# Attention masks through 32x32 array tiles, and the first latent projections inside the causal slots

## The diff under test

`add_masks` replaces the identity matmuls: for each 32-column tile g of the array and each bank b, a 32x32 block of the identity in row tile (g + b) mod 4 streams the mask rows of that tile, so that the banks of one g use different row tiles. The masks are stored rolled by 32 b rows to fit, in 8 planes of 512 instead of 5. The bias of the latent mask, the layer norms, projections, lengths, products and turns of the first latent sequence, and the layer norm of the second, move from the latent stage into the causal stage's slots 23 to 35, and the latent loop starts at c = 0. Some buffers move to make room.

```diff
+            def add_masks(banks):
+                for g in range(G):
+                    for b, bank, m in banks:
+                        r = (g + b) % G
+                        put(bank[rows32(g), :], identb[rows32(r), rows32(r)], m[b][rows32(r), :], stop=False)
...
             def a_pair(u):
-                    for k in range(2):
-                        last = put(halfA[k], identb[:, :], hide, stop=False)
+                    add_masks([(k, halfA[k], hide) for k in range(2)])
...
             def pair(ph, u, causal, before):
-                    if causal:
-                        for k in range(2):
-                            put(halfA[k], identb[:, :], causal_q, stop=False)
...
-                    if causal:
-                        for k in range(2):
-                            put(halfB[k], identb[:, :], causal_k, stop=False)
+                if causal:
+                    add_masks([(k, halfA[k], causal_q) for k in range(2) if on_s]
+                              + [(2 + k, halfB[k], causal_k) for k in range(2) if on_t])
...
# TensorE, at the end of causal slot u (behind turn_max)
+            def first_latent(u):
+                if u == 26:
+                    pe_until.wait_ge("c_down", B)
+                    l_in(0)
+                if u == 28:
+                    pe_until.wait_ge("l_lcT", 2)
+                    pe_until.wait_ge("d_vz", B)
+                    put(M[0][:, :], lcT[0][:, 0, :], lwq[:, :]).then_inc(s_("l_qk"), 1)
+                    put(M[1][:, :], lcT[0][:, 0, :], lwkv[:, 0:INNER]).then_inc(s_("l_qk"), 1)
+                if u == 29:
+                    pe_until.wait_ge("l_sq", 1)
+                    put(M[0][:, :], lcT[0][:, 1, :], lwkv[:, 0:INNER]).then_inc(s_("l_qk"), 1)
+                if u == 30:
+                    pe_until.wait_ge("l_sq", 2)
+                    put(M[1][:, :], lcT[0][:, 0, :], lwkv[:, INNER:]).then_inc(s_("l_v"), 1)
+                if u == 31:
+                    pe_until.wait_ge("l_sq", 3)
+                    put(M[0][:, :], lcT[0][:, 1, :], lwkv[:, INNER:]).then_inc(s_("l_v"), 1)
+                if u == 33:
+                    pe_until.wait_ge("l_va", 1)
+                    pe_until.wait_ge("l_qkn", 1)
+                    l_turn(0, 0, 1)
+                if u == 34:
+                    pe_until.wait_ge("d_mTs", NU)
+                    pe_until.wait_ge("l_qkn", 2)
+                    l_turn(0, 1, 2)
+                    pe_until.wait_ge("l_va", 2)
+                    pe_until.wait_ge("l_qkn", 3)
+                    l_turn(0, 2, 0)
+                if u == 35:
+                    pe_until.wait_ge("l_qkT", 1)
+                    l_in(1)
...
             def latent_attention():
                 pe_until.wait_ge("d_x", B)
-                pe_until.wait_ge("d_vz", B)
-                pe_until.wait_ge("c_down", B)
-                for c in range(-2, B + 3):
+                pe_until.wait_ge("l_bias", 2)
+                for c in range(B + 3):
...
# ScalarE, at the end of causal slot u
-                nc.scalar.preload_act_table_set("exp_and_others")
+                nc.scalar.preload_act_table_set("natural_log_exp_and_others")
...
+                if u == 26:
+                    l_in(0)
+                if u == 28:
+                    l_raw(0, 0, 0)
+                    l_raw(0, 1, 1)
+                if u == 29:
+                    l_raw(0, 2, 0)
+                if u == 30:
+                    l_vals(0, 1, 1)
+                if u == 31:
+                    l_rsqrt(0)
+                    l_vals(0, 0, 0)
+                if u == 33:
+                    l_turned(0, 0, 1)
+                if u == 34:
+                    l_turned(0, 1, 2)
+                    l_turned(0, 2, 0)
+                if u == 35:
+                    l_in(1)
...
# GpSimd, in slot u
+                    if u in (24, 27):
+                        l_crs(u // 27)
+                    if u == 31:
+                        l_products(0)
...
# VectorE, at the end of slot u
+                    if u in (23, 26):
+                        l_cmom(u // 26)
+                    if u in (24, 27):
+                        l_cn(u // 27)
+                    if u == 30:
+                        l_lengths(0)
+                    if u == 33:
+                        l_bias()
```

More of the change, by code:

```diff
@@ L36 @@
         "minus_half"]
-WIDE = ["identb", "hide", "causal_q", "causal_k", "sel", "sel2"]
 def decoder(nc, x, ctx_in, mask, mask_t, sq_a, sq_x, sq_d, rows_a, rows_d, cols, ident_in, head_in, rope_in,
@@ L86, in decoder @@
         cos_sin, block1 = rope_sb[:, 0:4 * T], rope_sb[:, 4 * T:4 * T + 128]
[L87 to L90, removed]
+        wide_sb = sb("wide_sb", [128, 8, 512], bf16)
+        hide, causal_q, causal_k = ({b: wide_sb[:, i + b, :] for b in range(lo, lo + 2)}
+                                    for i, lo in ((0, 0), (2, 0), (2, 2)))
+        sel = wide_sb[:, 6, :].rearrange("p (i k) -> p i k", i=GH)
+        sel2 = wide_sb[:, 7, :].rearrange("p (i k) -> p i k", i=GH)
         ones = sb("ones", [128, 128])
@@ L126, in decoder @@
         rs = sb("rs", [128, B, 2])
-        n2, rlen, nt1, nt2 = (sb(n, [128, B * H]) for n in ("n2", "rlen", "nt1", "nt2"))
         lrow = sb("lrow", [128, 2, B, 128])
-        abT = many(6, "abT", [128, 3, T])
+        abT_all = sb("abT", [128, 6, 3, T])
+        abT = [abT_all[:, i, :, :] for i in range(6)]
         zz = many(2, "zz", [128, 2, GH, T])
@@ L168, in decoder @@
         flat_p = [t[:, :, :].rearrange("p h t -> p (h t)") for t in probs]
-        qks = flat_p[0][:, 0:3 * INNER].rearrange("p (k e) -> p k e", k=3)
+        qks = abT_all[:, :, :, :].rearrange("p c i t -> p (c i t)")[:, 0:3 * INNER].rearrange("p (k e) -> p k e", k=3)
         lprob = [flat_p[1][:, i * 1024:(i + 1) * 1024].rearrange("p (a c f q) -> p a c f q", a=2, c=2, f=2)
@@ L172, in decoder @@
         lqT = [flat_p[2][:, i * 512:(i + 1) * 512].rearrange("p (j t) -> p j t", j=4) for i in range(2)]
+        n2, rlen, nt1, nt2 = (flat_p[1][:, i * B * H:(i + 1) * B * H] for i in range(4))
         sqr = [flat_p[0][:, i * 512:(i + 1) * 512] for i in range(2)]
@@ L190, in decoder @@
         mask_row = sb("mask_row", [1, B * T], u8)
-        bias_row = sb("bias_row", [1, B, T], bf16)
+        bias_row = zz[0][0:1, :, :, :].rearrange("o i h t -> o (i h t)").bitcast(bf16).rearrange("o (b t) -> o b t", b=B)
         mask_col = sb("mask_col", [128, B], u8)
@@ L554, in causal_attention @@
                         turn_max("d", u + 1, ("b_h", G * CH))
+                    first_latent(u)
             def l_scores(c, v):
@@ L611, in l_turn, with l_in @@
                 last.then_inc(s_("l_t"), 1)
+            def l_in(t):
+                pe_until.wait_ge("d_ln", t + 1)
+                pe_until.wait_ge("l_cn", t + 1)
+                transpose(M[1][:, 0:T], xn_all[:, t, :], ident[:, :])
+                transpose(M[1][:, T:2 * T], cn[t % 2][:, :], ident[:, :]).then_inc(s_("l_in"), 1)
+            def first_latent(u):
[30 more added lines that the diff above has]
+                    l_in(1)
             def latent_attention():
@@ L687, in latent_attention @@
                         pe_until.wait_ge("l_qkT", 3 * n + 1 if nxt else 0)
[L688 to L691, removed]
+                        l_in(t)
             prologue()
@@ L818, in hidden_layer @@
                             .then_inc(s_("b_silu"), 1)
-                nc.scalar.preload_act_table_set("exp_and_others")
+                nc.scalar.preload_act_table_set("natural_log_exp_and_others")
             def causal_attention():
-                for u in range(-5, NU):
+                for u in range(-5, NU + 4):
                     if 0 <= u < NU:
@@ L881, in l_rsqrt, with l_in, first_latent @@
                 a(lr[:, :], lr[:, :], ACT.Exp, scale=-0.5).then_inc(s_("l_lr"), 1)
+            def l_in(t):
+                act_until.wait_ge("l_in", t + 1)
+                act_until.wait_ge("l_v", 2 * (t - 1))
+                a(lcT[t % 2][:, 0, :], M[1][:, 0:T], ACT.Identity, bias=COL["ln_l_b"], scale=COL["ln_l_w"])\
+                    .then_inc(s_("l_lcT"), 1)
+                a(lcT[t % 2][:, 1, :], M[1][:, T:2 * T], ACT.Identity, bias=COL["ln_x_b"], scale=COL["ln_x_w"])\
+                    .then_inc(s_("l_lcT"), 1)
+            def first_latent(u):
+                if u == 26:
+                    act_until.wait_ge("d_v", B - 1)
+                    l_in(0)
[10 more added lines that the diff above has]
+                if u == 33:
+                    act_until.wait_ge("d_pv", B)
+                    l_turned(0, 0, 1)
[4 more added lines that the diff above has]
+                    l_in(1)
             def latent_attention():
[L884 to L887, removed]
+                act_until.wait_ge("l_bias", 2)
+                for c in range(B + 3):
                     on, nxt, prev = 0 <= c < B, 0 <= c + 1 < B, 0 <= c - 1 < B
@@ L1075, in causal_attention, with l_crs, l_products @@
```

(57 more changed lines are left out.)

## The computation

```python
x = x + L0_attn(layernorm(x))               # 16 heads of 8; mask j <= i; fitness-weighted softmax
x = x + L0_xattn(layernorm(x), ctx, ctx)    # 16 heads, rotary
x = x + L0_ffn(layernorm(x))                # fake-quantised int8
x = x + L1_attn(layernorm(x))               # causal softmax attention, 16 heads of 8
x = x + L1_xattn(ctx, layernorm(x), mask)   # latent attention, 8 heads of 64, q and k normalised
x = x + L1_ffn(x)                           # fp6 fake-quantised linear layer

def L1_xattn(x, latents, mask):
    x, latents = layer_norm(x) * ln_x_w + ln_x_b, layer_norm(latents) * ln_l_w + ln_l_b
    q = latents @ Wq
    k, v = split(concat([x, latents]) @ Wkv)
    q, k = l2norm(q) * q_scale, l2norm(k) * k_scale
    sim = where(full_mask, q @ k.T * 8, -max)
    return layer_norm(softmax(sim) @ v @ Wo)
```

## Where the time went without the edit

| | |
|---|---|
| time before, median of 3 | 878.55 us (878.38 to 878.92) |
| the profiled execution: time, span | 879.52 us, 877.8 us |
| TensorE matmul busy | 724.8 us (83%) |
| VectorE busy | 612.9 us (70%) |
| ScalarE busy | 375.2 us (43%) |
| GpSimd busy | 366.9 us (42%) |
| chain that ended last, by engine | PE 67%, DVE 16%, issue 6%, POOL 5%, ACT 4% |

### Its profile

One profiled execution on the slowest core, in us unless ns is written; L12 is line 12 of the kernel. 1 busy time (PEld: TensorE's weight loads), 2 busy tenths in 40 slices (PEclk: granted clock), 3 DMA queues, 4 the chain that ended last, 5 costly groups with the idle time before them and its releaser, 6 DMA issues.

```text
span 877.8 us, 20108 instructions
## 1 busy us (share of the span) xinstructions
PE 724.8 (83%) x7904; PEld 469.3 (53%) x7948; DVE 612.9 (70%) x1455; ACT 375.2 (43%) x724; POOL 366.9 (42%) x571
## 2 busy tenths in 40 slices
PE   3399999977999965288998985999999989999984
PEld 3245665545666642145555552566666666665663
DVE  5757999964999976447777652467776777677654
ACT  1246556412444425023333333455555555555530
POOL 7216666534454425755664312133223322333220
PEclk9999999977999995579999996999999999999995
DMA  8000000000000000000000000000000000000000
GB/s 273 2 1 3 3 2 1 3 2 1 3 1 3 2 1 1 0 1 2 2 2 2 2 1 1 1 1 4 4 5 7 4 4 4 4 4 5 4 7 6
DMA packets 8640, 8.36 MB, mean 10 GB/s; under 512 B 1186, under 2 KB 7266, under 8 KB 8547
## 3 DMA queue, kind: packets, MB, share of 16 engines
q1 hardware_dynamic: 8546, 7.08, 2.6%
HBM read 6.03 MB, written 1.05 MB: 8 GB/s over the span
## 4 chain that ended last, share of the span: by engine, by line
PE 67%; DVE 16%; issue 6%; POOL 5%; ACT 4%; DMA 0%; SPq 0%; ACTq 0%; POOLq 0%; DVEq 0%
PE sA L270 20%; PE M L270 17%; PE OB L270 16%; PE sB L270 9%; DVE mx L1298 3%; DVE lmx L1399 2%; PE M L610 2%; DVE mm_hl L1305 1%; ACT lrow L874 1%; PE M L633 1%; DVE big L1273 1%; DVE rden L1242 1%; DVE big L1356 1%; DVE hmax L1359 1%; POOL rs L954 1%
## 5 line engine op out<-in xcount | busy, mean ns | idle before, releaser
L1298 DVE TENSOR_REDUCE mx<-sA 128x8 f32<-128x1024 f32 x64 | 78.2, 1222 | 49.9 <-PE sA L270 48.5
L781 ACT ACTIVATE probs<-sB 128x1024 f32<-128x1024 f32 x64 | 65.5, 1024 | 96.5 <-PE sB L270 96.5
L1095 POOL TENSOR_TENSOR big<-big,lr 128x512 f32<-128x512 f32 x48 | 48.7, 1042 | 90.3 <-ACT lr L881 90.3
L950 POOL TENSOR_SCALAR rs<-mom 128x1 f32<-128x1 f32 (+1 forms) x100 | 19.6, 196 | 145.2 <-DVE mom L1154 138.2
L270 PE MATMUL sA<-zz,qk 32*128 32x512 f32 x256 | 76.2, 669 | 3.3 <-POOL zz L1012 3.3
L270 PE MATMUL sB<-zz,qk 32*128 32x512 f32 x256 | 74.8, 658 | 0.0
L1012 POOL TENSOR_TENSOR zz<-qk,head_sb 128x512 f32<-128x512 f32 x64 | 65.2, 1040 | 16.8 <-ACT qk L836 15.5
L270 PE MATMUL M<-lwkv,xcT 128*128 128x512 f32 x128 | 70.6, 637 | 0.3 <-ACT probs L855 0.3
L954 POOL TENSOR_TENSOR rs<-rs,col_sb 128x1 f32<-128x1 f32 (+1 forms) x100 | 56.8, 568 | 8.3
L270 PE MATMUL OB<-probs,vz 128*32 128x128 f32 x1536 | 52.4, 278 | 5.1 <-DVE oT L1244 3.7
L1242 DVE RECIPROCAL rden<-OB 128x128 f32<-128x128 f32 x48 | 45.8, 954 | 10.6 <-PE OB L270 10.4
(11 more groups left out here) (279 smaller groups left out, 1811.3 us busy)
## 6 DMA issues: line engine op xcount, KB each, us to landing
x_res<-x_dram SPq DMA_DIRECT2D x4, 256.0 KB, 3.1
out_dram<-x_res SPq DMA_DIRECT2D x16, 64.0 KB, 1.5
wide_sb<-wide_in_dram SPq DMA_DIRECT2D x1, 640.0 KB, 4.9
lwkv<-l_wkv_dram SPq DMA_DIRECT2D x1, 512.0 KB
sqx_sb<-sq_x_dram SPq DMA_DIRECT2D x1, 384.0 KB, 5.2
rope_sb<-rope_in_dram SPq DMA_DIRECT2D x1, 320.0 KB, 6.6
sqd_sb<-sq_d_dram SPq DMA_DIRECT2D x1, 256.0 KB
lwq<-l_wq_dram SPq DMA_DIRECT2D x1, 256.0 KB
```

What stands on the lines that cost most here:

```text
L781: a(half_of(probs[c % 3], u), sB[:, :].rearrange("p (h t) -> p h t", t=T), ACT.Exp, scale=SCALE)\
L1095: p.tensor_tensor(qkn[n % 2][:, k, :].rearrange("p (h e) -> p h e", e=LD), qkr[n % 2][:, k, :].rearrange("p (h e) -> p h e", e=LD), spanne ...
L1298: v.tensor_reduce(mx[hf][:, :], sA[:, :].rearrange("p (h t) -> p h t", t=T), AX.X, ALU.max)\
```

## On the chip

New time over old: 0.9723, so faster.

The changed kernel takes 854.10 us (median of 3, 851.40 to 857.57) against 878.55 us (878.38 to 878.92): 0.9723 of the time before, 95% interval 0.9690 to 0.9755. That is 24.45 us less.

What follows compares the result with a forecast made beforehand. The prediction took TensorE to set the causal stage's pace, with VectorE nearly full in the first attention. Terms: -11 (causal masks) -2 (first attention) -18 (join) +6.5 (slots) = -24.5 us, giving 854 us, range 843 to 866.

Steps and rivals of the forecast that it cites:

- The mask time in a causal slot falls by 0.35 us: Causal slots, TensorE: sixteen 32x32 masks issued in 0.54 us instead of 0.96 us of masks; overlapping, they free 0.35 us a slot.
- The estimate of 34 ns for each: Causal slots: each small mask's load and matmul take about 34 ns, from value sums needing 1.08 us for 32 instructions.
- the feared other way: Small masks don't overlap, about 0.1 us each: +20 us causal, some 8 us first attention, 895 us in all; slower 0.06.
- VectorE has slack, so all of it comes back, 11 us: Causal stage: in 32 slots VectorE has slack, so the 0.35 us freed in each counts fully, about -11 us.
- The first attention gains 2 us: First attention: eight small masks a slot, VectorE nearly full, idling 0.43 us in two slots of about 8 us; -2 us.
- The join brings 18 us and the pieces cost 6.5 us in the slots: Causal to latent stage: the nearly 21 us hole shrinks, -18 us; projections, transposes and waiting lengthen the causal slots, +6.5 us.
- 1.2 us was forecast: End of the causal stage: the last residual is delayed about 1.2 us by the mask bias ahead of it on VectorE.
- the 2.5 us that was forecast: Behind the last causal residual: three turns of keys and queries and their copies remain, 2.5 us in all.
- the 11.5 us forecast: Net of the join: -18 us between the stages and +6.5 us in the causal slots, -11.5 us.
- the 13 us forecast: Both mask terms together: about -11 us in the causal slots and -2 us in the first attention.

## Looking back

### Why the prediction came out as it did

The forecast was 854 us and the kernel takes 854.10 us, but that the sum met the time is luck: its errors cancel. **The main cause of the gain is the join of the two stages**: with the first latent sequence's preparation in the last causal slots, and the masks as they were, the kernel took 0.9841 of the time before (13.9 us less), and in the traces the time from the last causal maximum to the first latent scores fell from 30.1 us to 12.6 us. The 32x32 masks alone took it to 0.9899 (8.9 us less).

- *The mask time in a causal slot falls by 0.35 us.* Too cautious: it fell by 0.59 us, from 0.96 to 0.37 us, since sixteen masks start within about 0.05 us. The estimate of 34 ns for each, taken from the value sums, was ten times too long, and the feared other way, masks one after the other for 1.6 us, is out.
- *VectorE has slack, so all of it comes back, 11 us.* This step failed. VectorE had slack while the masks were long (8.9 us of waiting for scores in 55 us), but with shorter masks it became the engine that is waited for: two slots went from 8.97 to 8.62 us, 0.35 us kept of 1.18 us. The reason is a hold: GpSimd's products (2.04 us) now cover both VectorE's cast and its subtraction of the maxima, which take 0.52 and 0.96 us, where before the products' end met the cast alone (0.46 us) and the subtraction took 0.17 us. TensorE waits 0.78 us for them. It was shown by moving the products ahead by one step in the changed kernel: the two instructions took 0.17 us each, two slots 7.85 us instead of 8.61 us, so that 1.12 of the 1.18 us came back. For the whole kernel that move brought no gain clear of the scatter (ratio 0.9660, interval 0.9600 to 0.9721, against 0.9723, 0.9690 to 0.9755). The same move with the old masks changed nothing (ratio 1.0003). Only in the last slots, without that overlap, all of the freed time was kept (7.76 us for two). In total the causal stage gave 8.8 us in the trace, of the forecast's 11 us: the mask time freed was under-sized and the share that comes back over-sized.
- *The first attention gains 2 us.* It gained nothing: its two-slot period is 8.06 us before and after. The masks there stand ahead of a wait for VectorE, and the scores still wait 0.31 us for it with the small masks. That VectorE idles 0.43 us was no room for a gain; it waits there for scores that have themselves waited for VectorE.
- *The join brings 18 us and the pieces cost 6.5 us in the slots.* Right in mechanism, wrong in both sizes. Ahead of the last maximum only 3.4 us were paid, 3.0 us of it in the last three slots: two of the five projections stand behind that maximum, in the time that was a hole. The last residual came 2.8 us later behind the last maximum than before, where 1.2 us was forecast: the mask bias takes those 1.21 us, VectorE waits another 0.98 us for the deviation, from which the latent products keep GpSimd, and the head output ahead of both comes 0.96 us later; 0.33 us of waiting for TensorE is gone. But the 20.7 us between residual and first latent scores shrank to 0.35 us, not to the 2.5 us that was forecast, because the turns were done before the residual ended and the last copy 0.20 us after it. Nor did TensorE mostly wait in the old gap: between 527 and 547 us its matmuls were busy 10.5 of 20 us. Another 2.1 us, which the forecast had not counted, came in the first latent sequence: from its scores to its shift it took 7.8 us and now 5.7 us. Eight score matmuls that took 2.08 us take 1.13 us; the granted clock over them was 0.50 (1.2 GHz), behind 2.60 us without a matmul, and is 1.00 (2.4 GHz).

By the rows the join thus nets 20.4 - 3.4 - 2.8 + 2.1 = 16.3 us, more than the 11.5 us forecast, and the masks 8.8 us, less than the 13 us forecast. The two errors cancel. The spans of the two profiled executions, before and after, differ by 28.2 us; the rest of that, some 3 us, lies in the stages ahead of the causal one. Whether the change brought it stays open: the first causal maximum stood at 376.46 us before, at 373.42 us in the changed kernel, and at 381.62 us in the kernel with the products moved ahead (same masks). The mean granted clock between 180 and 220 us goes with it: 0.70, 0.83 and 0.57. Why it differs was not tried.

### What to carry to other kernels

Time freed on the engine that sets the pace comes back only as far as the next loop lets it: before counting it once for every slot, follow the other engines' chain through a slot as if it came earlier, and ask which of their instructions will now overlap. A preparation that stands alone between two stages can be spread over the last slots of the stage before; here its price was about the busy time of what it added ahead of the last critical instruction, three projections of 1.02 us and 3.0 us paid. A sum that meets the time is no proof of its terms: each half timed alone shows which of them hold.

### What the runs showed of the hardware

Sixteen 32x32 bf16 masks of 512 columns, four to a bank in four banks, took 0.37 us from the first to the next matmul, where four 128x128 ones took 0.96 us.

An instruction of VectorE on 128x8 numbers can take 0.96 us instead of 0.17 us while GpSimd multiplies in SBUF: GpSimd's two products ended at 451.06 and 452.06 us, a cast of the maxima at 451.08 us (0.52 us instead of 0.17 us) and their subtraction at 452.08 us, so each ended 0.02 us after the product that ran when it started. The maximum ahead of them, which reads PSUM, kept its 1.23 us under the same products. The Trainium skill, page "SBUF — State Buffer", section "SBUF: two separate sides", says that GpSimd and some of VectorE's instructions, those with two inputs in SBUF among them, share a pair of ports that one of them holds for its whole instruction while the other is blocked. The trace agrees for the subtraction, which has two such inputs.
